# Attention on one core: outputs kept by features, three score banks, packed causal tiles, two sum chains, maxima rows by VectorE and DMA

## The edit

In `attend`: the finished head stays in the layout that the matmul leaves (features on partitions) in the one bank `acc`, the reciprocal of its 256 columns of denominators and the product are taken there, and it goes by four DMAs to `z_t` ([B, D, S]). The copy, the four transposes and the grouping are gone; norm1 and mlp turn each 512-feature row tile of z with four transposes as they load it. The bank this frees becomes a third `et` bank. Causal key tiles are packed, so that 9 blocks of 512 columns hold what were 12 blocks of 128 to 512. The quarters take query tiles (r, 7-r) where they were (r, 4+r) in the causal stage. GpSimd's cross chain of five additions becomes two interleaved chains. The maxima are turned with one small transpose; VectorE copies their high part and subtracts for the low part, and two DMAs put them as two rows into the query stack, where 17 rows of 1024 were written before. The contraction of the second scores has 99 rows, where it had 113. The order of the work per head is new.

```diff
-K_EXP = 3 * DK + M_ROWS
+K_EXP = K_MAX + 2
-    E_BANKS = 2
+    E_BANKS = 3
+    EARLY = ((0, 1), (2, 3), (7,)) if causal else ((0,), (1,), (2,), (3,))
+    LATE = ((6,), (5,), (4,)) if causal else ((4,), (5,), (6,), (7,))
+    TILES = ((0, 1, 7, 4), (2, 6, 3, 5)) if causal else ((0, 1, 2, 3), (4, 5, 6, 7))
+    CHAINS = ((1, 3, 5, 7), (2, 4, 6))
+    def key_blocks():
+        if not causal:
+            return [(i, h * HALF, ((i, h * HALF, (h + 1) * HALF),)) for i in range(NC) for h in range(NS)]
+        whole = [(i, HALF, ((i, HALF, S),)) for i in range(4)]
+        first = [(i, 0, (*(((NC - i, (NC - i) * P, S),) if i else ()), (i, i * P, HALF))) for i in range(4)]
+        last = (4, 0, ((4, HALF, S),))
+        return [first[0], whole[0], first[1], whole[1], last, first[2], whole[2], first[3], whole[3]]
+    def query_blocks(r):
+        return (r, NC - 1 - r) if causal else (r, HPG + r)
-        acc = [s.bank(f"acc{i}") for i in range(2)]
+        acc = s.bank("acc")
 # sync
+            def max_rows(n):
+                sp.wait_ge(row_hi_done, n + 1)
+                sp.dma_start(f32(qst[n % RING][K_MAX:K_MAX + 1, :]), f32(row_hi[n % 2][:, :])).then_inc(row_in[n % 2], 16)
+                sp.wait_ge(mx_read, number[n, TURN] + 1)
+                sp.dma_start(f32(qst[n % RING][K_MAX + 1:K_EXP, :]), f32(row_lo[n % 2][:, :])).then_inc(row_in[n % 2], 16)
 # tensor
-                pe.matmul(rows, shift[n % 2][:, :], ident[:, :], is_transpose=True, start=True, stop=False)
-                pe.matmul(rows, shift_hi[:, :], minus[:, :], start=False, stop=True).then_inc(shift_turned, 1)
+                pe.wait_ge(mx_read, number[n, TURN])
+                pe.transpose(turned(n), shift[n % 2][:, :], ident[:, :]).then_inc(mx_done, 1)
-            def turn_acc(n):
-                pe.wait_ge(acc_copied, n + 1)
-                for j in range(HPG):
-                    last = pe.transpose(acc[n % 2][:, j * P:(j + 1) * P], acc_sb[:, j * P:(j + 1) * P], ident[:, :])
+            def full_head(n):
+                for x in range(4):
+                    max_tiles(n + 1, LATE[x])
+                    exp_block(n, 2 * x)
+                    exp_block(n, 2 * x + 1)
+                if n:
+                    values(n - 1, 1)
+                if n + 1 < HEADS:
+                    turn_max(n + 1)
+                for x in range(4):
+                    max_tiles(n + 2, EARLY[x])
+                    exp_block(n, 8 + 2 * x)
+                    exp_block(n, 9 + 2 * x)
+                values(n, 0)
 # scalar
-            def copy_acc(n):
-                act.activation(acc_sb[:, :], acc[n % 2][:, :], ACT.Copy).then_inc(acc_copied, 1)
 # vector
-                dve.tensor_tensor(qst[n % RING][3 * DK:K_EXP, :].rearrange("r (c f) -> r c f", c=NC),
-                                  acc[n % 2][0:M_ROWS, 0:P].unsqueeze(1).broadcast_to([M_ROWS, NC, P]),
-                                  blk[3 * DK:K_EXP, :, :], ALU.mult).then_inc(qrow_done, 1)
+                dve.tensor_copy(row_hi[n % 2][:, :], turned(n)).then_inc(row_hi_done, 1)
+                dve.wait_ge(row_hi_done, n + 1)
+                dve.tensor_tensor(row_lo[n % 2][:, :], turned(n), f32(row_hi[n % 2][:, :]), ALU.subtract).then_inc(mx_read, 1)
-                dve.reciprocal(rden[:, :, :], turned[:, 2:4, 0:P:DK]).then_inc(rden_done, 1)
+                dve.reciprocal(rden[:, :], acc[:, 2 * P:]).then_inc(rden_done, 1)
 # norm1 and mlp, tensor
+                for d in range(ND):
+                    last = pe.transpose(z_rows[t % 2][:, d * P:(d + 1) * P], z[t][:, d, :], ident[:, :])
```

More of the change, by code:

```diff
@@ L380, in _, with attend, home @@
                 batch(b, b == B - 1)
-def attend(nc, stage, causal, ident, blk17, tri, scr, z_groups):
+def attend(nc, stage, causal, ident, tri, scr, z_t):
     q_split, k_split, v_heads, len_mask = scr
-    def key_tile_blocks(i):
-        return [(h, max(h * HALF, i * P if causal else 0), (h + 1) * HALF)
-                for h in range(NS) if not causal or i * P < (h + 1) * HALF]
+    HEADS = GROUPS * HPG
+    RING = 4
+    HALVES = 2
+    E_BANKS = 3
+    READY = 3
+    TURN = NC
+    EARLY = ((0, 1), (2, 3), (7,)) if causal else ((0,), (1,), (2,), (3,))
+    LATE = ((6,), (5,), (4,)) if causal else ((4,), (5,), (6,), (7,))
+    TILES = ((0, 1, 7, 4), (2, 6, 3, 5)) if causal else ((0, 1, 2, 3), (4, 5, 6, 7))
+    CHAINS = ((1, 3, 5, 7), (2, 4, 6))
+    LINKS = NC - 1 - len(CHAINS)
+    PAIRS = NC // 2
+    assert HPG == RING
+    def home(i):
+        if not causal or i < 4:
+            return i, 0
+        return (4, 4 * P) if i == 4 else (NC - i, i * P)
+    def key_blocks():
[5 more added lines that the diff above has]
+        return [first[0], whole[0], first[1], whole[1], last, first[2], whole[2], first[3], whole[3]]
+    BLOCKS = key_blocks()
+    NE = len(BLOCKS)
+    written = {i: max(k for k, (_, _, parts) in enumerate(BLOCKS) if any(p[0] == i for p in parts)) + 1 for i in range(NC)}
+    half_end = [max(written[i] for i in TILES[h]) for h in range(HALVES)]
+    CUTS = tuple(i for half in TILES for i in half)
@@ L392, in query_tile_blocks @@
     def query_tile_blocks(j):
         end = (j + 1) * P if causal else S
-        return [(h, h * HALF, min((h + 1) * HALF, end)) for h in range(NS) if h * HALF < end]
+        return [(h * HALF, min((h + 1) * HALF, end)) for h in range(NS) if h * HALF < end]
     def from_tile(i):
         return lambda j: not causal or j >= i
-    NE = sum(len(key_tile_blocks(i)) for i in range(NC))
-    e_before = [sum(len(key_tile_blocks(i)) for i in range(t)) for t in range(NC + 1)]
-    HEADS = GROUPS * HPG
@@ L418, in attend @@
         vst = [s.sb(f"v{i}", [P, NC * DK]) for i in range(RING)]
-        pt = [[s.sb(f"weights{i}_{t}", [P, S]) for i in range(NC)] for t in range(2)]
+        pt = [[s.sb(f"weights{i}_{t}", [P, HALF if causal and i == 4 else S]) for i in range(5 if causal else NC)]
+              for t in range(2)]
         ones = s.sb("ones", [P, DK])
[L421 to L430, removed]
+        shift = [s.sb(f"shift{i}", [P, NC]) for i in range(2)]
+        row_hi = [s.sb(f"row_hi{i}", [NC, P], F32R) for i in range(2)]
+        row_lo = [s.sb(f"row_lo{i}", [NC, P], F32R) for i in range(2)]
+        pair = [[s.sb(f"pair{i}_{t}", [P, S]) for i in range(PAIRS)] for t in range(2)] if causal else None
+        chain = None if causal else [[s.sb(f"chain{c}_{t}", [P, S]) for c in range(2)] for t in range(2)]
+        rden = s.sb("rden", [P, 2 * P])
+        zt = [s.sb(f"zt{i}", [P, 2, P]) for i in range(2)]
         tri_sb = s.sb("tri", [P, S]) if causal else None
@@ L440, in attend @@
         mx_done = s.sem("mx_done")
[L441 to L444, removed]
+        mx_read = s.sem("mx_read")
+        row_hi_done = s.sem("row_hi_done")
+        row_in = [s.sem(f"row_in{i}") for i in range(2)]
         et_done = s.sem("et_done")
@@ L449, in attend, with mx_order, head, scores @@
         av_done = s.sem("av_done")
-        acc_copied = s.sem("acc_copied")
-        acc_turned = s.sem("acc_turned")
         rden_done = s.sem("rden_done")
         z_done = s.sem("z_done")
-        z_out = s.sem("z_out")
+        z_out = [s.sem(f"z_out{i}") for i in range(2)]
+        def mx_order():
+            def head(n, groups):
+                for group in groups if n < HEADS else ():
+                    yield tuple((n, j) for j in group)
+            yield from head(0, EARLY)
+            yield from head(0, LATE)
+            yield ((0, TURN),)
+            yield from head(1, EARLY)
+            for n in range(HEADS - 1):
+                yield from head(n + 1, LATE)
+                yield ((n + 1, TURN),)
+                yield from head(n + 2, EARLY)
+        place, number, freed = {}, {}, {}
+        last_in = [0, 0]
+        for b, group in enumerate(mx_order()):
+            for x, tile in enumerate(group):
+                place[tile], number[tile], freed[tile] = (b % 2, x * HALF), len(number), last_in[b % 2]
+            last_in[b % 2] = len(number)
+        def scores(n, j, a, z):
+            buffer, at = place[n, j]
+            return mx[buffer][:, at + a:at + z]
+        def turned(n):
+            return mx[place[n, TURN][0]][0:NC, 0:P]
+        def weights(n, i, a, z):
+            buffer, first = home(i)
+            return pt[n % 2][buffer][:, a - first:z - first]
         block = s.block()
@@ L471, in load, with store @@
                 sp.dma_start(f32(kst[u][3 * DK:K_MAX, :]), len_mask[n, :].unsqueeze(0)).then_inc(qk_in[u], 16)
-                wait(sp, av_done, UNITS * (n - 3))
+                wait(sp, av_done, HALVES * (n - 3))
                 sp.dma_start(vst[u][:, :], v_heads[n, :, :]).then_inc(v_in[u], 16)
[L475 to L481, removed]
+            def max_rows(n):
[3 more added lines that the diff above has]
+                sp.dma_start(f32(qst[n % RING][K_MAX + 1:K_EXP, :]), f32(row_lo[n % 2][:, :])).then_inc(row_in[n % 2], 16)
+            def store(n):
```

(147 more changed lines are left out.)

218 lines of the change are left out of this document (104 added, 114 removed).

## What the kernel has to compute

```python
def _mha(x, kv, Wq, Wk, Wv, mask, causal):              # B=4, S=1024, D=512, H=16, dk=32
    Q, K, V = (einsum('bsd,hdk->bhsk', t, W) * mask for t, W in ((x, Wq), (kv, Wk), (kv, Wv)))
    energy = einsum('bhsk,bhtk->bhst', Q, K)            # padded key columns and, if causal, later keys: -inf
    out = einsum('bhst,bhtk->bhsk', softmax(energy / sqrt(dk)), V) * mask
    return out.transpose(0, 2, 1, 3).reshape(B, S, H * dk)
x1 = layernorm(x + _mha(x, x, Wq1, Wk1, Wv1, mask0, True))
x2 = layernorm(x1 + _mha(x1, ctx, Wq2, Wk2, Wv2, mask1, False))
x3 = layernorm(x2 + (relu(x2 @ fc1.T + b1) * mask0) @ fc2.T + b2)
out = ctx attention of x3 plus x3
```

## Where the time went without the edit

| quantity | value |
|---|---|
| time, median of 3 (range) | 3264.74 us (3262.08 to 3271.07) |
| profiled execution: its own time, and its span | 3260.82 us, 3259.1 us |
| PE busy, share of the span | 2871.9 us, 88% |
| DVE busy | 1989.7 us, 61% |
| POOL busy | 1440.7 us, 44% |
| ACT busy | 1384.2 us, 42% |
| mean granted TensorE clock | 0.939 |
| DMA | 361.80 MB, mean 111 GB/s |

### Its profile

The page is one execution under the profiler, slowest core; times in us unless marked ns, Lnnn a source line. Parts: engine busy times, 40 slices in busy tenths (PEclk is TensorE's granted clock), DMA queues, the critical chain, the costliest instruction groups (busy, mean ns, idle before and its releaser), DMA issues. The chain is left out here.

```text
span 3259.1 us, 54153 instructions
## 1 busy us (share of the span) xinstructions
PE 2871.9 (88%) x20864; PEld 2055.0 (63%) x20864; DVE 1989.7 (61%) x3213; ACT 1384.2 (42%) x2817; POOL 1440.7 (44%) x1292
## 2 busy tenths in 40 slices
PE   7997899999999114999799999999999589699999
PEld 6886666666666113788466666666665477587777
DVE  5342666666666445543477777777776688534443
ACT  1221455555555342111166666666666244222222
POOL 0000566666666331000188888888888455200000
PEclk9999899999999556999799999999999799899999
DMA  6554333333332998654322323223231432222210
GB/s 247 182 212 154 89 90 91 105 94 95 93 87 71 181 180 203 219 201 183 103 70 64 89 69 82 72 68 82 64 82 42 140 103 91 91 94 93 91 39 33
DMA packets 239203, 361.80 MB, mean 111 GB/s; under 512 B 28066, under 2 KB 142882, under 8 KB 238948
## 3 DMA queue, kind: packets, MB, share of 16 engines
q1 hardware_dynamic: 238948, 358.34, 37.5%
HBM read 223.49 MB, written 134.76 MB: 110 GB/s over the span
## 5 line engine op out<-in xcount | busy, mean ns | idle before, releaser
L695 DVE TENSOR_REDUCE cross_shift<-cross_mx 128x1 f32<-128x1024 f32 x512 | 603.2, 1220 | 200.0 <-PE cross_mx L505 198.0
L618 ACT ACTIVATE cross_weights<-cross_et 128x512 f32<-128x512 f32 x1024 | 555.7, 595 | 228.1 <-PE cross_et L525 227.4
L664 POOL TENSOR_TENSOR cross_chain<-cross_chain,cross_weights 128x1024 f32<-128x1024 f32 x256 | 612.9, 2394 | 76.5 <-ACT cross_weights L618 48.8
L691 DVE CUSTOM_DVE_ANT_0 self_mx<-self_mx,self_tri 128x128 f32<-128x128 f32 (+7 forms) x512 | 381.6, 776 | 199.1 <-PE self_mx L505 199.1
L618 ACT ACTIVATE self_weights<-self_et 128x512 f32<-128x512 f32 (+3 forms) x768 | 361.9, 490 | 305.6 <-PE self_et L525 293.4
L525 PE MATMUL cross_et<-cross_q_stack,cross_k_stack 113*128 113x512 f32 x1024 | 370.0, 441 | 2.8 <-ACT cross_weights L618 2.8
L656 POOL TENSOR_TENSOR self_pair<-self_weights 128x896 f32<-128x896 f32 (+3 forms) x256 | 327.8, 1281 | 66.5 <-ACT self_weights L618 45.2
L505 PE MATMUL cross_mx<-cross_k_stack,cross_q_stack 97*128 97x512 f32 x1024 | 285.6, 401 | 22.1 <-DMA cross_k_stack<-len_mask 20.4
L525 PE MATMUL self_et<-self_q_stack,self_k_stack 113*128 113x512 f32 (+3 forms) x768 | 277.7, 403 | 3.4 <-ACT self_weights L618 0.7
L539 PE MATMUL cross_acc<-cross_weights,cross_v 128*32 128x256 f32 x4096 | 273.9, 385 | 0.0
L525 PEld LDWEIGHTS cross_et<-cross_q_stack,cross_k_stack 113*128 113x128 f32 x1024 | 168.0, 188 | 165.0 <-ACT cross_weights L618 104.8
(11 more groups left out here) (194 smaller groups left out, 5140.2 us busy)
## 6 DMA issues: line engine op xcount, KB each, us to landing
self_k_stack<-k_split SPq DMA_DIRECT2D x192, 128.0 KB
self_q_stack<-q_split SPq DMA_DIRECT2D x192, 128.0 KB
cross_k_stack<-k_split SPq DMA_DIRECT2D x192, 128.0 KB
cross_q_stack<-q_split SPq DMA_DIRECT2D x192, 128.0 KB
proj_raw<-in_xt SPq DMA_DIRECT2D x16, 1024.0 KB, 8.2
v_heads<-proj_v_batch SPq DMA_DIRECT2D x8, 2048.0 KB, 7.7
q_split<-proj_stage0hi SPq DMA_DIRECT2D x16, 512.0 KB, 3.9
q_split<-proj_stage0lo SPq DMA_DIRECT2D x16, 512.0 KB, 4.8
```

The costliest lines, as they stand in the source:

```text
L618: act.activation(pt[n % 2][i][:, a:z], et[k % E_BANKS][:, 0:z - a], ACT.Exp, scale=SCALE)\
L664: pool.tensor_tensor(chain[n % 2][:, :], so_far[:, :], pt[n % 2][i][:, :], ALU.add).then_inc(sum_done, 1)
L691: dve.tensor_tensor_reduce(out=scores, in0=scores, in1=tri_sb[:, S - end:S], scale=-1.0, scalar=3e38, op0=ALU.add, op1=ALU.min, accum_out= ...
L695: dve.tensor_reduce(out, mx[m % 2][:, :], AX.X, ALU.max, negate=True).then_inc(red_done, 1)
```

## On the chip

Slower: a run takes 0.99% more time than it did.

The change made the kernel slower: 3299.82 us (median of 7, 3289.26 to 3309.22) against 3267.06 us for the kernel before in the same comparison, a ratio of 1.0099 with a 95% interval of 1.0075 to 1.0124. The loss of 1% is clear of the noise, but it is under the 2% from which the forecast's chances count a kernel as slower; by them it is "same".

The account below looks back on a forecast made before the run. The prediction took TensorE to bound both attention stages. It summed -145 us of gains, +20 for delayed maxima and +12 for mlp transposes to -113 us, giving 3152 us; it predicted 3150 us, range 3080 to 3215.

Parts of the forecast that it names:

- the forecast's chances: For the whole kernel against the one before: faster 0.93, same 0.02, slower 0.05.
- The price of the operation: VectorE's reciprocal grows from 8 to 256 columns; 8 took 198 ns, 256 were estimated at 1 to 2 us.
- The charge for it: In attention, VectorE's longer reciprocal delays the maxima that TensorE waits for; charged at 20 us.
- What leaves TensorE's queue: In both attention stages, work and waits taken from TensorE shorten the stage until the next engine binds; about 145 us gained.
- one matmul of the maxima: One of the two TensorE matmuls that turn the maxima goes; estimated gain 10 us in all.
- the third bank with better filling: Half of the 104.8 us of second-scores weight-load waits in cross, 50 us; with packing and fuller quarters, 40 us in self.
- The transposes in mlp: In mlp, four transposes per tile, 32 tiles at 0.36 us, cost up to 12 us.
- The path to the other side: Long reciprocal and maxima-row DMA before the scores cost TensorE over 1.2 us per head, 128 times; near 3300 us; slower 0.05.

## Review

### Why the prediction was wrong

The main cause: the reciprocal of the denominators runs over 256 columns, where it ran over 8, and takes 1736 ns, where it took 198, once per head, in the loop between VectorE and TensorE. With a copy of the same shape in its place (403 ns, the division left out) the new kernel takes 3095.94 us and not 3299.82, and with only the wide reciprocal put into the old kernel that one takes 3428.79 us and not 3272. The operation's length thus costs 204 us of the new kernel, which is more than the 176 us that everything else brings.

- **The price of the operation.** The prediction estimated 1 to 2 us for 256 columns; 1.74 was measured. That was right.
- **The charge for it, the step that failed.** It charged "20 us" for the delay of the maxima, 0.16 us per head, and gave no working for it. VectorE's busy share before was 69% in self and 76% in cross attention, which looks like room. But VectorE was idle because it waited for TensorE's next score tile (199 us in self and 198 us in cross attention before), and in the new kernel TensorE in its turn waits for VectorE: in self attention for a tile of maxima scores to be read (99.9 us), in cross attention for the one accumulator bank, which the division has to read first (59.3 us). Two buffers of maxima scores let one be ahead of the other by a tile or two; they do not make a long operation free. Measured: 1.00 us per cross head and 2.27 per self head for 1.33 us of added work, 209 us in both stages.
- **The clock, not thought of.** TensorE idles 1.57 us in a self head of the new kernel, and the granted clock from 420 to 880 us is 0.89, against 1.00 both before and with the copy. With half of the reciprocal and an idle time of 0.92 us per head it was 0.99. Of the 2.27 us per self head about 0.9 are more than the wait grew, and they go with this clock: an estimate from the two mean clocks gives (0.99 - 0.89) x 11.36 = 1.1 us. That the idle time causes the lower clock is argued and not shown, since no run set the clock by itself. For it speak the series of three lengths, the level of 0.50 that was seen to begin within 2 us of an idle time, and the kernel with the reciprocal in two places, where 1.57 us of idle time at another point of the self head came with 0.89 again. The transfers are not the reason: with the copy the DMA engines are as busy at the same point of a head, at a clock of 1.00.
- **What leaves TensorE's queue.** The prediction summed the four transposes (46 us), one matmul of the maxima (10), and the third bank with better filling (50 in cross and 40 in self attention) to 145 us of gain. Measured with the copy: self attention 134 us shorter and cross attention 42 us shorter, 176 in all. The total was a little small, but that it came so near was partly luck: by stage the forecast was 68 us for self and 78 us for cross attention, half and nearly twice of what was measured. Taking only the third bank back cost 61 us, 44 of them in cross attention, where 50 were forecast and the wait of weight loads for ScalarE fell from 104.8 to 32.5 us. So in cross attention the rest came to almost nothing, as far as a cost taken with the long reciprocal in place can be subtracted, although the transposes are gone; with the copy the matmuls of the maxima scores there are busy for 367 us, where the same 1024 of them took 286, and no run says why. In self attention the matmuls of the denominators, as many as before, fell from 348 to 234 us of busy time, which fits the fuller quarters, but no run tried these alone.
- **The transposes in mlp.** "Up to 12 us" were charged; from the first up matmul of mlp to the first output matmul of the last stage it takes 281.8 us before and 281.3 after, since TensorE had waits there to put them in. Between the last maxima matmul of cross attention and that first up matmul it takes 61.3 us before and 67.1 after: TensorE waits 12.0 us for z to come by DMA and then for GpSimd's rows, where it waited 25.3 us for these rows alone. Together that is at most 6 us.
- **The path to the other side.** The prediction named the operation rightly, "the long reciprocal ... between VectorE and the scores", over 1.2 us per head, "near 3300 us", and gave it a chance of 0.05. The measured time is near that one, but by another sum: the wait and the clock cost 204 us and not about 154, and the gains were larger. By the 2% limit a time of 3300 us is "same", to which it gave 0.02. The DMA of the maxima rows, the other half of that sentence, stopped nothing: no wait for it stands among TensorE's waits.

The Trainium skill, in "VectorE: DVE Perf Modes" under "First, the fixed hardware budget", says that the reciprocal is done by iterative-divide operations with a repeat count of 8. It gives no duration. The runs agree that it is costly: (1736 - 198) / 248 is 6.2 ns for each further column, and the copy of all 256 columns takes 403 ns, a quarter of the reciprocal's 1736.

### What to carry to other kernels

A layout that saves a transpose may spread a per-row scalar over many columns; count the elements of every operation on it again, and those of a reciprocal at its own rate (6.2 ns per column here). Idle time of an engine that trades tiles with the bounding engine through two buffers is not slack. Price an added operation there at its full length first, and ask what stands behind it and which bank it holds. Measured per us added, it was 0.5 us in cross and 1.1 in self attention in the old order, and 0.75 and 1.7 in the new one; the 0.7 over 1 goes mostly with the clock. Before believing a sum of savings, replace the one operation that grew by a cheap one of the same shape; here that split +33 us into -176 and +204 (the rest of the difference is that the two were timed in different comparisons).

### What the runs showed of the hardware

Stalls of 1.57 us that come once per 11 us stood beside a mean granted clock of 0.89, wherever in the head they stood; stalls of 1.31 us per 11.6 us (the new kernel with two score banks, 0.93 to 0.94) and of 1.50 us per 12.9 us (the old kernel with the wide reciprocal, 0.94) had a clock in between, stalls of 0.92 us per 9.8 us stood beside 0.99, and stalls of 0.97 us per 14.6 us beside 1.00. In the kernel with the reciprocal in two places, two stalls of 0.74 and 0.73 us close together per cross head stood beside 0.94. After the stall whose end is at 706.75 us TensorE went on at 2.4 GHz and dropped to 1.2 GHz between 708 and 709 us, while it was fully busy. Of the 1.56 us per head that self attention lost between half and the whole reciprocal, 0.65 us are waiting; the other 0.9 go with the lower clock.
